# Last block of a decoder kernel: the skip product D·x moved to mid-round and accumulated with the state's product; first norm ahead of the scan

**Profile.** The page is one execution under the profiler, slowest core; times in us unless marked ns, Lnnn a source line. Parts: engine busy times, 40 slices in busy tenths (PEclk is TensorE's granted clock), DMA queues, the critical chain, the costliest instruction groups (busy, mean ns, idle before and its releaser), DMA issues. The chain is left out here.

```text
span 2101.9 us, 33023 instructions
## 1 busy us (share of the span) xinstructions
PE 1837.7 (87%) x10292; PEld 1309.8 (62%) x10300; DVE 1542.8 (73%) x3078; ACT 1183.4 (56%) x2873; POOL 388.6 (18%) x276
## 2 busy tenths in 40 slices
PE   3478999999999999999999999999964759888885
PEld 2256777767777777777767777767742235555563
DVE  4989787887877878787887877863227956776674
ACT  1125666666666666666666666666653435555542
POOL 1122122121221213122121221211000001222122
PEclk7679999999999999999999999999986869999988
DMA  7422213222132221213222132210002111212211
GB/s 224 99 68 69 68 54 88 61 70 67 48 85 62 68 80 50 75 50 84 65 70 65 50 85 56 70 30 16 11 16 88 50 35 61 75 60 73 72 60 46
DMA packets 80707, 137.78 MB, mean 66 GB/s; under 512 B 6044, under 2 KB 57096, under 8 KB 80392
## 3 DMA queue, kind: packets, MB, share of 16 engines
q1 hardware_dynamic: 79208, 135.86, 22.5%
q10 hardware_dynamic: 1440, 1.18, 0.2%
HBM read 107.66 MB, written 16.78 MB: 59 GB/s over the span
## 5 line engine op out<-in xcount | busy, mean ns | idle before, releaser
L866 DVE TENSOR_TENSOR_SCAN a_state<-a_dT,a_state 128x256 f32<-128x256 f32 x512 | 352.2, 750 | 7.3 <-ACT a_dT L584 0.3
L466 POOL TENSOR_TENSOR a_rstd<-a_var,a_mhalf 128x2 f32<-128x2 f32 x80 | 111.1, 1388 | 852.1 <-DVE a_var L931 423.2
L628 ACT ACTIVATE a_ex<-a_S,a_nmax 128x256 f32<-128x256 f32 x512 | 238.2, 476 | 50.4 <-DVE a_nmax L942 48.8
L647 ACT ACTIVATE a_exT<-a_X 128x512 f32<-128x512 f32 x256 | 153.1, 598 | 185.6 <-PE a_X L1300 184.0
L942 DVE TENSOR_REDUCE a_nmax<-a_S 128x2 f32<-128x512 f32 x256 | 162.5, 676 | 118.0 <-PE a_S L1286 118.0
L637 ACT ACTIVATE a_ex<-a_ex,a_erec 128x256 f32<-128x256 f32 x512 | 217.1, 499 | 7.6 <-DVE a_erec L947 7.6
L858 DVE TENSOR_TENSOR a_state<-a_state,a_kT 128x1024 f32<-128x1024 f32 x128 | 162.9, 1273 | 13.1 <-DMA a_state<-v_scratch 13.1
L1315 PE MATMUL a_V<-a_exT,a_xv 128*64 128x256 f32 x1024 | 141.6, 398 | 34.1 <-ACT a_exT L647 34.1
L1300 PE MATMUL a_X<-a_ident,a_ex 128*128 128x128 f32 x1024 | 157.4, 276 | 11.8 <-ACT a_exT L647 8.9
L877 DVE TENSOR_TENSOR a_rS<-a_state,a_rT 128x1020 f32<-128x1020 f32 x128 | 155.7, 1216 | 8.1 <-PE a_O L1214 3.3
L1300 PEld LDWEIGHTS a_X<-a_ident,a_ex 128*128 128x128 f32 x1024 | 123.7, 141 | 50.4 <-issue 19.9
(11 more groups left out here) (292 smaller groups left out, 3536.2 us busy)
## 6 DMA issues: line engine op xcount, KB each, us to landing
a_state<-v_scratch SPq DMA_DIRECT2D x128, 512.0 KB
a_x<-in_x SPq DMA_DIRECT2D x16, 256.0 KB, 11.7
v_scratch<-a_vT SPq DMA_DIRECT2D x32, 128.0 KB
a_xm<-in_x SPq DMA_DIRECT2D x16, 256.0 KB, 2.8
a_cx<-in_ctx SPq DMA_DIRECT2D x16, 256.0 KB, 3.0
a_xr<-a_xw SPq DMA_DIRECT2D x16, 256.0 KB, 2.4
x_scratch<-a_x SPq DMA_DIRECT2D x16, 256.0 KB, 6.1
y_scratch<-a_y SPq DMA_DIRECT2D x16, 256.0 KB, 2.2
```

Source lines behind the costliest of these rows:

```text
L628: ins = act.activation(ex[n % 4][:, t, :], s_bank[i][:, t * T:(t + 1) * T], ACT.Exp, bias=nmax[:, n, t:t + 1], accum_out=esum[:, n, t:t + 1])
L647: act.activation(exT[i][:], x_bank[:], ACT.Copy).then_inc(x_free.sem, 1)
L866: ins = dve.tensor_tensor_scan(state[u % 4][:, k, :], dT[:, u // NJ, :], state[u % 4][:, k, :], 0.0, ALU.mult, ALU.add)
```

**Starting point.**

| What | us |
|---|---|
| Three runs | 2114.94 median (2108.43 to 2125.67) |
| Profiled execution | 2103.74; its span 2101.9 |
| TensorE busy in the span; VectorE; ScalarE | 1837.7 (87%); 1542.8 (73%); 1183.4 (56%) |
| Last block | about 1705 to 2102, 20 rounds |
| One transposition of a tile (4 pieces), the start of it to the start of the next | about 0.45 |
| `bx` (4 records) | 0.97 |
| `out` (4 records), from start to the next use | about 0.5 |
| `down` (12 records) | 1.78 |
| the mean of softplus `dd` (8 records) | about 1.85 |
| VectorE per piece: dbx product 0.41, scan 0.68, one norm (2 pieces) 0.70 to 0.73 | |
| ScalarE: query bias (2 pieces) 0.84; copy of a transposed tile 0.60; reload of a function table 1.28 | |
| Mean record of `z` (128) against that of `q`, of the same shape (128) | 0.549 against 0.392 |

**Task.**

```python
x3 = x2 + down_projection(h_q)                      # end of the first layer ("down")
y1 = layernorm(x3)
delta = mean(softplus(y1 @ W_delta.T + b_delta))    # z, then dd
dA, dBx = exp(delta * A), delta * (y1 @ B.T)        # decay, bx
hs = scan(h = dA * h + dBx)                         # 16 states, 256 steps
x4 = x3 + hs @ C.T + D * y1                         # "yo": state's part + skip part
y2 = layernorm(x4)
x5 = x4 + softmax((y2 @ W.T + b) @ ctx.T) @ ctx     # q, s, pT, pv
out = x5 + int8_matmul(quantise(layernorm(x5)))     # yq, yqT, out
```

**Change tried.** The product with `ddiag` gets a function of its own (`skip_product`), made over all 256 columns at once (`ddiag` grows from 128 to 256 columns, zeros off the diagonal) and placed in mid-round behind `bx`. The state's part (`state_out`) adds to the same PSUM bank and becomes TensorE's last operation of the round, behind the transposition of `y1`. VectorE makes the first norm ahead of the scan. On TensorE `bx` comes behind the transpositions of stages d and c, and `out` and the mean come ahead of `down`. ScalarE copies `y1T` ahead of the softmax's exponentials and makes the decay ahead of the query bias; one store changes places with a copy. The order of the banks follows.

```diff
@@ -1515,7 +1515,7 @@
         wdeltaT, wxT = sb("wdeltaT", [P, C, D]), sb("wxT", [P, C, D])
         bT, cT = sb("bT", [P, C, NS]), sb("cT", [NS, D])
         wqT = sb("wqT", [P, C, D], BF16)
-        ddiag = sb("ddiag", [P, C, P])
+        ddiag = sb("ddiag", [P, C, D])
         a_col, one_mean = sb("a_col", [NS, 1]), sb("one_mean", [P, NS])
         cols = sb("cols", [P, 3 * C])
         wscale, bias, dsrow = (sb(n, [P, D]) for n in ("wscale", "bias", "dsrow"))
@@ -1651,9 +1651,10 @@
                 link(dve.reciprocal(inv[:, 0:1], scale[:, 0:1]))
                 for s in (gs, us):
                     link(dve.tensor_scalar(s[:], s[:], scale[:, 0:1], None, ALU.mult))
+                link(dve.memset(ddiag[:], 0.0))
                 dve.wait_ge(*W.emptied("vec", 0))
                 for f in range(C):
-                    dve.tensor_scalar(ddiag[:, f, :], ident[:], cols[:, 2 * C + f:2 * C + f + 1], None, ALU.mult)
+                    dve.tensor_scalar(ddiag[:, f, f * P:(f + 1) * P], ident[:], cols[:, 2 * C + f:2 * C + f + 1], None, ALU.mult)
 
             @block.tensor
             def _(pe):
@@ -1873,8 +1874,8 @@
             NR = 8
             R = Shared([m2.bank(f"R{n}") for n in range(NR)], [m2.sem(f"R{n}_full") for n in range(NR)],
                        [m2.sem(f"R{n}_free") for n in range(NR)],
-                       [("z", B_), ("pT", E_), ("cxT", C_), ("pv", E_), ("bx", B_), ("yqT", D_), ("out", D_),
-                        ("y2T", C_), ("down", A_), ("q", C_), ("dd", B_), ("s", C_), ("yo", B_), ("y1T", A_)], B, 4)
+                       [("z", B_), ("pT", E_), ("cxT", C_), ("pv", E_), ("yqT", D_), ("y2T", C_), ("bx", B_),
+                        ("yo", B_), ("out", D_), ("dd", B_), ("down", A_), ("q", C_), ("s", C_), ("y1T", A_)], B, 4)
             x2_in, cx_in, cxe_in, x3_kept, x4e_in, out_done = (
                 flag(n, 16) for n in ("x2_in", "cx_in", "cxe_in", "x3_kept", "x4e_in", "out_done"))
             var_done = [flag(f"var_done{k}") for k in range(3)]
@@ -1927,14 +1928,14 @@
                             sp.wait_ge(*R.emptied("yo", b - 1))
                         sp.wait_ge(*x3_done.at(b))
                         sp.dma_start(res[:], x3[:]).then_inc(x3_kept.sem, 16)
-                    if d is not None:
-                        sp.wait_ge(*o6_done.at(d))
-                        sp.dma_start(rows_of(out_d, d), o6[:]).then_inc(out_done.sem, 16)
                     if c is not None:
                         if later(c):
                             sp.wait_ge(*R.emptied("pv", c - 1))
                         sp.wait_ge(*R.emptied("yo", c))
                         sp.dma_start(x4e[:], x4[:]).then_inc(x4e_in.sem, 16)
+                    if d is not None:
+                        sp.wait_ge(*o6_done.at(d))
+                        sp.dma_start(rows_of(out_d, d), o6[:]).then_inc(out_done.sem, 16)
 
                 rounds(sp, body)
                 sp.wait_ge(*out_done.at(B - 1))
@@ -2016,16 +2017,18 @@
                         z_parts(b, zr, ACT.Relu).then_inc(R.free_sem("z"), 1)
                         act.wait_ge(*R.emptied("z", b))
                         steps.link(act.activation(za[:], za[:], ACT.Exp, scale=-1.0))
+                        act.activation(za[:], za[:], ACT.Ln, bias=1.0).then_inc(zl_done.sem, 1)
                     if d is not None:
                         evacuate("yqT", d, yqT, cast=True)
-                    if b is not None:
-                        act.activation(za[:], za[:], ACT.Ln, bias=1.0).then_inc(zl_done.sem, 1)
                     if c is not None:
+                        evacuate("y2T", c, y2T)
                         evacuate("cxT", c, cxT)
-                        evacuate("y2T", c, y2T)
-                        query_bias(c)
                     if b is not None:
                         decay(b)
+                    if c is not None:
+                        query_bias(c)
+                    if a is not None:
+                        evacuate("y1T", a, y1T)
                     if c is not None:
                         act.wait_ge(*max_done.at(c))
                         if later(c):
@@ -2035,8 +2038,6 @@
                             ins = act.activation(ex[:, t, :], R.tile("s")[:, t * T:(t + 1) * T], ACT.Exp,
                                                  bias=nmax[:, t:t + 1], accum_out=esum[:, t:t + 1])
                         ins.then_inc(R.free_sem("s"), 1)
-                    if a is not None:
-                        evacuate("y1T", a, y1T)
 
                 rounds(act, body, steps)
 
@@ -2169,10 +2170,9 @@
                         last_out(d)
                     if a is not None:
                         down(a)
+                        first_norm(a)
                     if b is not None:
                         scan(b)
-                    if a is not None:
-                        first_norm(a)
                     if c is not None:
                         score_max(c)
                     if b is not None:
@@ -2227,6 +2227,20 @@
                             ins = pe.matmul(R.tile("dd")[0:NS, 0:T], lhsT=one_mean[:], rhs=part[:, kc, :],
                                             start=part is zr and kc == 0, stop=part is za and kc == C - 1)
                     ins.then_inc(R.full_sem("dd"), 1)
+
+                def skip_product(b):
+                    claim("yo", b)
+                    for t in range(TT):
+                        for kc in range(C):
+                            pe.matmul(R.tile("yo")[:, t * D:(t + 1) * D], lhsT=y1T[:, kc, t * P:(t + 1) * P],
+                                      rhs=ddiag[:, kc, :], start=t == 0 and kc == 0, stop=False)
+
+                def state_out(b):
+                    pe.wait_ge(*hs_done.at(b))
+                    for t in range(TT):
+                        ins = pe.matmul(R.tile("yo")[:, t * D:(t + 1) * D], lhsT=hs[:, t * P:(t + 1) * P],
+                                        rhs=cT[:], start=False, stop=t == TT - 1)
+                    ins.then_inc(R.full_sem("yo"), 1)
 
                 def body(a, b, c, e, d):
                     if b is not None:
@@ -2242,43 +2256,35 @@
                         pe.wait_ge(*R.emptied("pT", e))
                         pe.wait_ge(*cxe_in.at(e))
                         to_rows("pv", e, pT, cxe, [P] * TT)
-                    if b is not None:
-                        small("bx", b, lambda kc: bT[:, kc, :], y1T)
                     if d is not None:
                         pe.wait_ge(*yq_done.at(d))
                         turn("yqT", d, yq, identb, cast=True)
-                        pe.wait_ge(*R.emptied("yqT", d))
-                        to_rows("out", d, yqT, wqT, [P] * C)
                     if c is not None:
                         pe.wait_ge(*n2_done.at(c))
                         turn("y2T", c, y2)
+                    if b is not None:
+                        small("bx", b, lambda kc: bT[:, kc, :], y1T)
+                        skip_product(b)
+                    if d is not None:
+                        pe.wait_ge(*R.emptied("yqT", d))
+                        to_rows("out", d, yqT, wqT, [P] * C)
+                    if b is not None:
+                        pe.wait_ge(*zl_done.at(b))
+                        mean_step(b)
                     if a is not None:
                         pe.wait_ge(*hq_done.at(a))
                         to_rows("down", a, hq, wdT, rows_in)
                     if c is not None:
                         pe.wait_ge(*R.emptied("y2T", c))
                         to_cols("q", c, wxT, y2T)
-                    if b is not None:
-                        pe.wait_ge(*zl_done.at(b))
-                        mean_step(b)
-                    if c is not None:
                         pe.wait_ge(*R.emptied("q", c))
                         pe.wait_ge(*R.emptied("cxT", c))
                         to_rows("s", c, qT, cxT, [P] * C)
-                    if b is not None:
-                        pe.wait_ge(*hs_done.at(b))
-                        claim("yo", b)
-                        for t in range(TT):
-                            for kc in range(C):
-                                part = R.tile("yo")[:, t * D + kc * P:t * D + (kc + 1) * P]
-                                pe.matmul(part, lhsT=hs[:, t * P:(t + 1) * P], rhs=cT[:, kc * P:(kc + 1) * P],
-                                          start=True, stop=False)
-                                ins = pe.matmul(part, lhsT=y1T[:, kc, t * P:(t + 1) * P], rhs=ddiag[:, kc, :],
-                                                start=False, stop=True)
-                        ins.then_inc(R.full_sem("yo"), 1)
                     if a is not None:
                         pe.wait_ge(*y1_done.at(a))
                         turn("y1T", a, y1)
+                    if b is not None:
+                        state_out(b)
 
                 rounds(pe, body)
```

**After the run.** New time over old: 0.9838, so faster.

The changed kernel takes 2081.35 us (median of four runs, 2078.20 to 2086.29) against 2119.21 (2108.43 to 2125.67) for the kernel before: ratio 0.9838, 95% interval 0.9805 to 0.9871. Its profiled execution took 2080.28 us.

What follows compares the result with a forecast made beforehand. A new cycle through yq was to bound the last block's round at about 22.0 to 22.4 us, 0.4 below the mean one: -6 us over 16 rounds, about as much given back by slow spells; forecast 2116 us, 2096 to 2136.

Steps and rivals of the forecast that it cites:

- its sum: Last block's new cycle per round: 6.95 + 8.3 + 0.1 + 4.4 + 1.2 + 1.0, about 22.0 to 22.4 us.
- slow spells that land elsewhere: Last block: slow-clock spells falling on the new cycle give back about the 6 us won over 16 rounds.
- VectorE's stretch to the quantised `yq`: Last block, from z's start, when the output now fills, to the quantised yq: VectorE needs 6.95 us.
- A slow z would hide in the idle time ahead of yq: Last block: a z of 3.49 instead of 2.00 us would hide in TensorE's about 1.4 us idle before yq's transposition.
- the new string: Last block: the newly tied cycle through yq, mid-round products, first norm, scan and state's part, about 22.0 to 22.4 us.
- The change ties another cycle: Last block: output fills only when z starts, so TensorE idles about 1.4 us for yq; round about 22.0 to 22.4 us.
- The output block shrinks: Last block: eight pieces (3.4 us) become four wide products (1.96) plus about 1.0 for the state's part; TensorE loses 0.4 us.
- The strongest way to slower: Last block: halved clock lands on skip, mean and down, 1.5 us in most rounds, for 2138 us; slower by over 1%: 0.17.

**Why the prediction was wrong.**

**The main cause of the gain is TensorE's clock in the last block.** The forecast was 2116 us; 2081.35 was measured against 2119.21 before. Over twelve steady rounds TensorE's clock was at the lower of its two levels for 36.8 and 48.1 us in two profiles of the kernel before, and for 3.4 us after. From the second of these profiles (2111.5 us span) to the one after (2078.4) 33.1 us are won: 26.7 in the fifteen rounds between the first and the last `z`, 1.9 behind them and 4.5 ahead. Those 4.5 are there when the block's first operation on ScalarE starts (1699.57 against 1695.08), in code ahead of it that the change hardly touches, and the first `z` scatters by 6.2 us over all profiles; they are not put down to the change. A steady round went from 23.08 to 21.34 us. The round in which the clock holds went only from 21.50 to 21.18; the other 1.42 of 1.74 us, about four fifths, are the low clock. Over twelve rounds that is 17.0 of the 26.7 us; 3.8 are the shorter undisturbed round, and 5.8 lie in the first three rounds, which were not taken apart. (By the first profile of the kernel before it is 13.0 of 19.1 us.) Before, `z`'s mean record was 0.549 to 0.579 us, after 0.425; in 126 us without low clock it is 0.392.

**Two things together keep the clock up here, and each alone does about half.** With a useless product in the gap ahead of `z` and nothing else changed, the kernel before was 0.9% faster (ratio 0.991, interval 0.9876 to 0.9944), and the low clock cost 0.58 us per round instead of 1.24 to 1.58. With only the skip product moved out of the output block, gap kept, it cost 0.62. With the gap put back into the changed kernel, by making the state's part ahead of the transposition, it cost 0.59. In these three the clock was low for 17 to 20 us of the twelve rounds. With the short block and no gap it costs 0.16, and with the old order in mid-round besides nothing (0 us at the lower clock). With useless products also in the gap ahead of the old output block the cost stayed as with one (0.56): there the clock fell to 0.50 although TensorE had stood idle for only 0.11 of the 9.5 us before. So filling gaps is not enough, and why the other half goes with the moved skip product is open. It changes the output block (pieces of 128 columns, every second with sixteen rows of the state) and puts a dense product into mid-round, and no run separates the two.

The Trainium skill, page "TensorE: Matmul & The Clock Gate", Part 1, says that the throttled state is the default and that activity releases it, with 1.2 and 2.4 GHz as the two levels; the trace agrees (granted 0.50 and 1.00). Its section "A second HAM failure mode: psum-queue depth-cycling" puts such swings down to short idle times between groups of products; the runs agree by half only, since the clock also fell with those idle times filled (1.00, 0.71, 0.50 in a row).

**What the forecast had wrong is mostly one term of its sum, and then the slow spells.** It set 22.0 to 22.4 us for a round without slow clock, and about 0.4 us more for slow spells that land elsewhere (its 6 us over sixteen rounds): some 22.6. Measured were 21.18 and 0.16, together 21.34. Of the 1.26 us between, 0.86 are VectorE's stretch to the quantised `yq`, set at 6.95 and measured at 6.09; over sixteen rounds that is 14 us, and 2116 would have read about 2102. The slow spells are 0.24 us per round, 4 us in all. About 5 us more come from the profile that it started from, whose mean round of 22.74 us was shorter than the 23.08 of the second one, so that there was more to win than it showed. The rest of the 35 us by which the forecast missed is not divided up.

**Step by step:**

- **VectorE needs 6.95 us from the filled output to the quantised yq.** This step failed, and it weighs most. Mis-sized: about 6.09 us in nine rounds of either kernel, 5.8 to 5.9 in four and 6.95 in one. The forecast took it from that one, in which VectorE's norm took 1.80 us instead of 0.74. GpSimd makes an addition beside the norm in either kind of round; in the slow one it began 0.37 us behind the norm, about when the norm's second half was due, in the other 0.41. The rows of the kernel before show both:

```profile
1816.63 1.80 DVE L2061 TENSOR_SCALAR d_y<-d_x,d_mv,d_rstd 128x256 f32<-128x256 f32 x2 [0.37 <-issue]
...
1817.00 1.28 POOL L1953 TENSOR_TENSOR d_rb<-d_x,c_bias 128x512 f32<-128x512 f32 x1
...
1976.99 0.74 DVE L2061 TENSOR_SCALAR d_y<-d_x,d_mv,d_rstd 128x256 f32<-128x256 f32 x2 [0.32 <-issue]
...
1977.40 1.47 POOL L1953 TENSOR_TENSOR d_rb<-d_x,c_bias 128x512 f32<-128x512 f32 x1
```

  With 6.09 the sum of the same terms is 21.1 to 21.5 us instead of 22.0 to 22.4, and 21.18 was measured. The Trainium skill, page "SBUF — State Buffer", section "SBUF: two separate sides", says that VectorE, in some of its instructions, and GpSimd hold a shared pair of ports by an exclusive lock, and that whichever starts first has it for the whole instruction. That fits the 1.80 us and the longer addition (1.47 instead of 1.28 us) where the norm came first, but no run here isolates it.
- **A slow z would hide in the idle time ahead of yq; slow spells that fall on the new string give back about as much.** This step failed in its mechanism. The forecast counted the 1.2 us per round that a slow `z` cost (22.7 less 21.5) as hidden, not as gone, and let the spells come back elsewhere. They nearly vanished: one of twelve steady rounds was lengthened by them (23.69 us), where 8 and 9 were in the two profiles before, and the 1.24 to 1.58 us per round that they cost fell to 0.16. No `z` of these rounds was slow any more, so whether one would hide was not put to the test. The prediction had seen that y1's copy no longer delays `z`, and drew nothing from it for the clock.
- **The change ties another cycle, with yq's transposition in it.** Right: TensorE now waits for yq (19.9 us in all), and with the old order in mid-round but the rest of the change the kernel took 2056.6 us, 25 less than the changed one (1.0% by the ratios, 0.9738 against 0.9838). This cycle ate part of the gain; the wait was 0.74 us in a steady round, not 1.4.
- **The output block shrinks from 3.4 us to 1.96 for the skip product plus about 1.0 for the state's part.** Right: 1.99 and 1.12 us. With only the skip product moved the undisturbed round went from 21.50 to 21.40 us, so by itself this moved it by almost nothing.
- **The strongest way to slower: halved clock on skip product, mean and down in most rounds.** It happened in one steady round: skip product 3.08 instead of 1.99 us.

**What to carry to other kernels.**

Where a product of one shape has two durations in a profile, cost the slow ones as a term of its own, look what TensorE did ahead of each, and ask whether the change takes that away; do not carry the loss over as a constant. Read a term of a cycle from all rounds, not from the one at hand: here that alone was worth 14 us of the forecast. Put work that waits for nothing (here `bx` and the skip product) where TensorE would wait for another engine, and try the last products ahead of the next round in few wide pieces and without a gap: here both together kept the clock up, and neither alone did.

**What the runs showed of the hardware.**

Useless work made a kernel faster: one product of 384 columns per round, 16 in all, 19 us less. And the clock fell behind a stretch almost without idle time: with both gaps filled TensorE stood idle for 0.11 us in all from 1847.28 to 1858.80, yet was granted 1.00 to 1856.80, then 0.71, then 0.50. In the kernel before it was granted 0.50 for 36.8 us of twelve rounds in one profile and for 48.1 in another, and the program took 2103.74 and 2113.3 us.
